# Splitting one VectorE addition into four, each behind its own gather, in a graph network's second edge stage

### What is the reference?

```python
h = jnp.maximum(_layernorm(x, axis=-1), 0.0)
x = x + _L1_gnn_ref(h, edge_index, edge_weight, ...)

def _L1_gnn_ref(h6_all, edge_index, edge_weight, W, b, W1, b1, W2, b2):
    row, col = (edge_index[0], edge_index[1])
    row_sl, col_sl, ew_sl = ...            # the edges and a self-loop on each node
    deg = jax.ops.segment_sum(ew_sl, row_sl, num_segments=N)
    dinv = jnp.where(deg > 0, jax.lax.rsqrt(deg), 0.0)
    norm = dinv[row_sl] * ew_sl * dinv[col_sl]
    xw = h6_all @ W
    msgs = xw[col_sl] * norm[:, None]
    h7 = jax.ops.segment_sum(msgs, row_sl, num_segments=N) + b
    h = jax.nn.relu(h7 @ W1 + b1)
    return h @ W2 + b2
```

### Which lines change?

Each of the four gathers of a quad signals a semaphore of its own (one for each of two slots). The one addition of 128x1024 becomes four of 128x256, each behind its own gather, placed between the counts; the semaphore of the additions counts chunks and not quads. The statistics of the first three chunks stand ahead of the fourth addition, that of the fourth chunk behind it.

```diff
--- before.py
+++ after.py
@@ -291,7 +291,8 @@
         counted = [t[:, :] for t in DS] + [t[:, :, :].rearrange("p a e -> p (a e)") for t in zT]
         UB2 = [[UB4[:, 0:2, :], UB4[:, 2:4, :]],
                [t[:, :, :, :].rearrange("p i c e -> p (i c e)").rearrange("p (i d) -> p i d", d=D) for t in ST]]
-        n_row, n_key, n_c0, n_sc = sems("n_row", 2), sems("n_key", 2), sems("n_c0", 2), sem("n_sc")
+        n_row, n_key, n_sc = sems("n_row", 2), sems("n_key", 2), sem("n_sc")
+        n_c0 = [sems(f"n_c0_{i}", 2) for i in range(Q)]
         (n_x1, n_st, n_mv, n_ve, n_rs, n_nb, n_h, n_cnt, n_en, n_fst, n_idx, n_U, n_UB, n_ht, n_look,
          n_sel, n_norm, n_root, n_turn) = [
             sem("n_" + n) for n in "x1 st mv ve rs nb h cnt en fst idx U UB ht look sel norm root turn".split()]
@@ -572,9 +573,9 @@
                 p = s.off
                 if p < NQ:
                     if p >= 2:
-                        pool.wait_ge(n_x1, p - 1)
+                        pool.wait_ge(n_x1, Q * (p - 1))
                     for i in range(chunks(Step(p))):
-                        gather(C0[p % 2][:, i, :], sums0, node_i[:, Q * p + i, 0:1], last_row, n_c0[p % 2])
+                        gather(C0[p % 2][:, i, :], sums0, node_i[:, Q * p + i, 0:1], last_row, n_c0[i][p % 2])
                 k = p - 2
                 if 0 <= k < NQ:
                     pool.wait_ge(n_UB, k + 1)
@@ -894,25 +895,39 @@
                     n = chunks(a)
 
                     dve.wait_ge(n_row[q], a.turns(2))
-                    for i in range(n):
-                        ins = dve.scalar_tensor_tensor(
+
+                    def count(i):
+                        return dve.scalar_tensor_tensor(
                             counted[i][:, 0:(i + 1) * P], row_s[q][:, 0:(i + 1) * P],
                             src_f[:, bass.ds(a.value(0, Q) + i, 1)], earlier[:, (Q - 1 - i) * P:], ALU.is_equal,
                             ALU.mult, accum_out=cnt2[q][:, i:i + 1])
+
+                    def add(i):
+                        row = kept[:, bass.ds(a.value(0, Q) + i, 1), :]
+                        dve.wait_ge(n_c0[i][q], a.turns(2))
+                        dve.tensor_tensor(row, row, C0[q][:, i:i + 1, :], ALU.add).then_inc(n_x1, 1)
+
+                    def spread(i):
+                        return dve.bn_stats(st[q][:, i, :], kept[:, bass.ds(a.value(0, Q) + i, 1), :]
+                                            .rearrange("p a d -> p (a d)"))
+
+                    count(0)
+                    ins = count(1)
+                    add(0)
+                    if n == Q:
+                        count(2)
+                        add(1)
+                        ins = count(3)
+                        add(2)
                     ins.then_inc(n_cnt, 1)
-                    if a.reg is None and a.off == NQ - 1:
-                        dve.wait_ge(n_c0[q], 16 * Q * (a.off // 2) + 16 * n)
-                    else:
-                        dve.wait_ge(n_c0[q], a.turns(2, 16 * Q))
-                    dve.tensor_tensor(quad(kept, a, slice(None)), quad(kept, a, slice(None)), C0[q][:, 0:n, :],
-                                      ALU.add).then_inc(n_x1, 1)
                     dve.wait_ge(n_sel, a.value(1))
                     dve.tensor_tensor(quad(norm, a), quad(found, a), quad(ew_f, a), ALU.mult).then_inc(n_norm, 1)
-                    pass_on(dve, (n_x1, a.value(1)))
-                    for i in range(n):
-                        ins = dve.bn_stats(st[q][:, i, :], kept[:, bass.ds(a.value(0, Q) + i, 1), :]
-                                           .rearrange("p a d -> p (a d)"))
-                    ins.then_inc(n_st, 1)
+                    pass_on(dve, (n_x1, a.value(0, Q) + n - 1))
+                    for i in range(n - 1):
+                        spread(i)
+                    add(n - 1)
+                    pass_on(dve, (n_x1, a.value(0, Q) + n))
+                    spread(n - 1).then_inc(n_st, 1)
                     dve.wait_ge(n_cnt, a.value(1))
                     dve.scalar_tensor_tensor(fst2[q][:, 0:n], cnt2[q][:, 0:n], 0.5, quad(off_s, a), ALU.is_lt,
                                              ALU.mult).then_inc(n_fst, 1)
```

### What did one profiled run look like?

The page is one execution under the profiler, slowest core; times in us unless marked ns, Lnnn a source line. Parts: engine busy times, 40 slices in busy tenths (PEclk is TensorE's granted clock), DMA queues, the critical chain, the costliest instruction groups (busy, mean ns, idle before and its releaser), DMA issues.

```text
span 1832.7 us, 29028 instructions
## 1 busy us (share of the span) xinstructions
PE 1613.2 (88%) x6406; PEld 1102.1 (60%) x6406; DVE 1419.0 (77%) x5552; ACT 1128.3 (62%) x2142; POOL 1229.1 (67%) x864
## 2 busy tenths in 40 slices
PE   6999999999999927667666089999999999999998
PEld 3556666666666615445444056666676666666666
DVE  8887877777777449777775688888888888888873
ACT  2335666666666402222222389889888989988884
POOL 5325888888887458888887766666666666666650
PEclk9999999999999968887887589999999999999999
DMA  9998666666666736655555789999999999999971
GB/s 375 417 417 325 163 201 185 183 183 197 188 183 174 203 76 115 120 110 107 112 115 114 168 210 268 264 270 272 268 270 273 267 267 270 269 264 266 271 225 77
DMA packets 148029, 398.73 MB, mean 218 GB/s; under 512 B 20144, under 2 KB 56756, under 8 KB 147974
## 3 DMA queue, kind: packets, MB, share of 16 engines
q1 hardware_dynamic: 88038, 278.61, 43.7%
q0 software_dynamic: 56416, 115.46, 33.3%
q10 hardware_dynamic: 3520, 4.07, 0.7%
HBM read 217.84 MB, written 180.23 MB: 217 GB/s over the span
## 4 chain that ended last, share of the span: by engine, by line
PE 35%; POOL 27%; DMA 17%; DVE 11%; issue 7%; SPq 1%; POOLq 0%; ACT 0%; DVEq 0%; ACTq 0%
DMA out_dram<-cg 13%; POOL sums_dram L503 9%; PE bank L1263 8%; POOL kept L600 8%; POOL b_rs L499 5%; PE bank L1256 4%; PE bank L1305 4%; PE bank L1270 4%; POOL cg L507 4%; DVE cg L980 4%; PE bank L1379 3%; PE bank L1368 3%; DMA sums_dram<-ub,sidx 2%; PE bank L1244 2%; PE bank L1202 2%
## 5 line engine op out<-in xcount | busy, mean ns | idle before, releaser
L1379 PE MATMUL bank<-w_sb,kept 128*128 128x256 f32 x1568 | 354.3, 379 | 0.0
L1368 PE MATMUL bank<-kept,w 128*128 128x512 f32 x784 | 354.0, 595 | 0.0
L600 POOL TENSOR_TENSOR kept<-kept 128x1024 f32<-128x1024 f32 x98 | 232.2, 2370 | 178.1 <-DVE cg L980 178.1
L1379 PEld LDWEIGHTS bank<-w_sb,kept 128*128 128x128 f32 x1568 | 298.6, 190 | 81.2 <-issue 46.3
L1332 PE MATMUL bank<-cg,en 128*128 128x256 f32 x386 | 132.6, 488 | 137.8 <-ACT cg L1133 78.9
L499 POOL TENSOR_TENSOR b_rs<-b_ve,minus_half 128x8 f32<-128x8 f32 x102 | 210.6, 2065 | 28.7 <-DVE b_ve L997 28.7
L1368 PEld LDWEIGHTS bank<-kept,w 128*128 128x128 f32 x784 | 142.2, 191 | 141.3 <-issue 141.3
L1171 ACT ACTIVATE kept<-kept,b_nb,b_rs 128x256 f32<-128x256 f32 x392 | 202.2, 589 | 21.5 <-DVE b_nb L970 21.5
L1161 ACT ACTIVATE kept<-kept,b_nb,b_rs 128x256 f32<-128x256 f32 x392 | 202.3, 589 | 10.2 <-DVE b_nb L970 10.2
L503 POOL DMA_INDIRECT sums_dram<-ub,sidx x96 | 163.0, 1698 | 54.7 <-issue 27.0
L1332 PEld LDWEIGHTS bank<-cg,en 128*128 128x128 f32 x386 | 94.6, 252 | 170.6 <-issue 152.8
(11 more groups left out here) (179 smaller groups left out, 3356.1 us busy)
## 6 DMA issues: line engine op xcount, KB each, us to landing
sums_dram<-cg SPq DMA_DIRECT2D x196, 512.0 KB, 11.9
kept<-in_x_dram SPq DMA_DIRECT2D x97, 512.0 KB, 5.9
kept<-sums_dram POOLq DMA_DIRECT2D x97, 512.0 KB, 10.0
cg<-sums_dram SPq DMA_DIRECT2D x97, 512.0 KB, 8.5
out_dram<-cg SPq DMA_DIRECT2D x97, 512.0 KB, 10.0
row_k<-keys_dram SPq DMA_DIRECT2D x24, 256.0 KB, 4.4
row_s<-in_src_dram SPq DMA_DIRECT2D x24, 256.0 KB, 4.0
row_d<-in_dst_dram SPq DMA_DIRECT2D x41, 128.0 KB, 3.6
```

What stands on the lines that cost most here:

```text
L600: pool.tensor_tensor(X1[k.slot(8)], X[k.slot(4)], H[k.slot(2)], ALU.add).then_inc(g_xh, 1)
L1368: ins = pe.matmul(bank[:, 2 + m, :], w01[:, c, m * P:(m + 1) * P], hT[k.slot(2)][:, c * GN:(c + 1) * GN], start=(c == 0), stop=(c == KC - 1))
L1379: ins = pe.matmul(to, rT[k.slot(2)][:, c * GN + j * P:c * GN + (j + 1) * P], w2_sb[:, c, :], start=False, stop=(c == KC - 1), skip_group_c ...
```

### How long did it take before?

| | |
|---|---|
| median of 3 runs | 1832.52 us |
| profiled execution, its own time | 1834.3 us |
| its span in the profile | 1832.7 us |
| TensorE (PE) busy | 1613.2 us, 88% |
| VectorE (DVE) busy | 1419.0 us, 77% |
| GpSimd (POOL) busy | 1229.1 us, 67% |
| ScalarE (ACT) busy | 1128.3 us, 62% |

### What did the forecast say?

The prediction took GpSimd's issues to pace the second layer's edge stage. Shorter holds of second scatters (9 us) and the head made 10.5 us, less one for new overlaps: 1823 us, range 1815 to 1833.

### Did it help?

Faster: a run takes 1.1% less time than it did.

| | before | after |
|---|---|---|
| median | 1833.17 us (4 runs, 1829.36 to 1833.86) | 1813.21 us (4 runs, 1812.45 to 1814.31) |
| span of the profiled execution | 1832.7 us | 1812.2 us |
| VectorE busy | 1419.0 us | 1424.0 us |
| GpSimd busy | 1229.1 us | 1214.8 us |

The ratio of after to before is 0.9891 (95% interval 0.9876 to 0.9907): 20.0 us less, 1.1% faster. VectorE works 5 us more, GpSimd 14 us less.

What follows compares the result with a forecast made beforehand.

Steps and rivals of the forecast that it cites:

- a shorter VectorE chain is worth nothing in the steady stage: Second layer's edge stage: GpSimd sets the pace and VectorE idles 2.84 us before its addition, so shortening its chain gains nothing.
- the hold lasts about as long as the rest of the addition: Second scatter of a quad, started during VectorE's addition: held for about the rest of that addition less 0.1 us.
- quarters of it hold less: Second scatter: a quarter-size addition, estimated at 0.42 us, holds it at most 0.3 us; the 0.73 us become 0.1 to 0.3.
- steady term: Second scatters of about 20 quads in the edge stage: 0.45 us saved in each, 9 us, 12 at best.
- new overlaps: Allowance against the gains for VectorE instructions newly meeting GpSimd's issues: one us taken off.
- The new holds that the forecast put as its risk: Additions and counts starting just ahead of issues: four 0.3 us holds replace one of 0.73; 20 quads cost 10 us, 1842 us.
- The head: Edge stage's start, GpSimd's 7.67 us wait for the first product: earlier additions and statistics save an estimated 1.5 us, once.
- the later stages move along unchanged: Stages after the second layer's edge stage, filled by TensorE: they shift along with no gain of their own.

### Why was the prediction right in kind and too small in size?

**The main cause.** GpSimd's issues of indirect DMAs set the pace of this stage, eight a quad, and VectorE's addition of 128x1024 was holding the second scatter of nearly every quad: 2.29 us instead of 1.56. The change cut the addition into quarters, and the quarters now fall where they hold little. Over 20 quads the second scatters went from 44.0 to 31.7 us, and the stretch from 277.6 to 263.3, which is 14.3 of the 20.5 us between the profiled executions. Cutting the addition into four, with nothing moved ahead, took the kernel to 1816.68 us from 1834.76 on the same chip, and the 20 quads to 266.3 us, 11.3 of the 14.3.

**That a shorter VectorE chain is worth nothing in the steady stage: right.** With two statistics of dead work added ahead of the whole addition the kernel took 1821.69 us instead of 1834.76, since the addition then started behind the scatter. With all four statistics put back behind the last addition of the changed kernel the 20 quads took 263.7 us, with the change as it is 263.3.

**That the hold lasts about as long as the rest of the addition, and that quarters of it hold less: right.** With four additions back to back a scatter that started among them took 1.57 us. The Trainium skill, "SBUF — State Buffer", section "Who interferes with whom", says that a VectorE instruction with two inputs from SBUF contends with a GpSimd instruction that reads SBUF, and that the one that starts second waits for the other's end. For a scatter that starts second the traces agree: it took 2.29 us with 0.85 us of the addition to run, and 1.56 us at nearly the same overlap with the addition replaced by a sum of the same length (1.22 us) that reads one input. For an addition that starts second they do not: quarters that began 0.35 us into a scatter of 1.56 us took 0.41 us, no longer than elsewhere. The same section tells of a probe in which a tensor_tensor did not stall a DMA; here it held the issue of an indirect DMA in 17 of the 20 quads, by 0.73 us at 908.79. In both points the measurement decides.

**The size of the steady term: wrong, too small.** The forecast was 9 us, 12 at best, by leaving each second scatter a remaining hold of 0.1 to 0.3 us out of 0.73, in 20 quads; less 1 us for new overlaps that is 8. Its 0.45 us a quad lies at the low end of the 0.43 to 0.63 that these holds leave. Measured were 14.3. The second scatter alone gave 12.3. It was held in 17 of the 20 quads, not in all, so the count was a little high; but 12.8 us of hold (what lies above 1.56 us a scatter) became 0.5, about 0.02 us a quad where some 0.28 was left standing, for the fourth addition starts after the scatter's start (909.01 against 908.66, 922.24 against 921.55) and holds nothing. The three statistics ahead of it, 1.08 us, are not what it takes: with all four put behind the last addition the second scatters came to 31.5 us, too, with the fourth addition over, or all but over, when the scatter starts, or starting just behind it. The other issues, for which the forecast had no gain, gave a further 2: gathers 3 and 4 lost 2.7 us (four gathers that had met a count, at 1.51 to 1.52 us, now take 1.01) and scatter 4 lost 1.7, while scatter 1 gained 1.7 and gathers 1 and 2 gained 0.5. The new holds that the forecast put as its risk, additions and counts that start just ahead of an issue, are in the 1.7 of scatter 1: an addition that started 0.08 us ahead of it made it 1.83 us long, and a count that started 0.24 us ahead, at 827.07, made it 1.87. They were real, and a seventh of what they replaced.

**The head: the chain as forecast, with more on top.** The forecast was 1.5 us; the head got 2.5 shorter. The chain up to ScalarE's normalization gave 1.56 of it: that began 12.68 us after the stage's first gather before, and 11.12 us after it now. With all statistics put behind the last addition it began after 12.24 us, so 1.1 of the 1.56 come from the statistics' place and 0.4 from the earlier additions. The other 0.9 lie in TensorE's join. TensorE had sat idle for about 30 us and began at the lower of its two clock levels (granted clock 0.50, 1.2 GHz); the fourth group of matmuls still ran at that level before and took 1.06 us, and ran at the higher one (1.00, 2.4 GHz) now and took 0.60. No part of the change explains this: with the addition only cut into four, the statistics where they were, that group took 0.60 us as well, and from the normalization to the first scatter it was 9.83 us, beside 10.62 before and 9.71 with the change; with the whole addition delayed by more work the group took 0.59. The forecast's 1.5 us for the chain came out, and the head's further 0.9 are luck.

**What was left out.** The end of the stage got 2.2 us shorter, and the last stage 1.0, and the stage began 0.5 earlier. The forecast had the later stages move along unchanged. Of the end, 1.0 us is the same hold: its second scatters took 6.25 us in all instead of 7.22, the first of them 1.56 instead of 2.30. The rest is mostly a wait for the scatters to land, 3.84 us before and 2.33 after. It is not explained by a part of the change: the end took 51.05 us before, 48.81 with the change, 46.81 with the addition cut alone, where that wait is absent, and 51.36 with the change less the early statistics, where it is 4.68. Why that landing is early or late was not tried. Over the profiled executions of all six kernels the last stage took from 816.0 to 820.7 us and the edge stage began between 659.9 and 662.4, so the 1.0 and the 0.5 can't be put down to the change.

Together: 14.3 for 8, 2.5 for 1.5, and 3.7 for nothing. The median, 1813.21 us, lies 1.8 us below the range of 1815 to 1833, and the sum, 20 us, is twice the 9.5 that were forecast. The step that failed is the steady term: a remaining hold of some 0.28 us a quad was charged to the second scatter, which the last addition no longer meets, and about 0.02 us remained.

### What carries over to other kernels?

Where GpSimd's DMA issues set the pace, compare the durations of equal issues: one that is longer in each round has met something, and the VectorE instruction that was running at its start names it. Then cut that instruction, let it start after the issue, or give it one input from SBUF less; each of the three took the second scatter's hold away here, or nearly all of it, and one did so with more work. One matrix as input is not by itself a safeguard: such an operation still made fourth scatters 0.17 us longer. When the gain of such a move is forecast, place the new instructions on the timeline beside each issue's start and charge only those that begin ahead of it.

### What did the runs show of the hardware?

An indirect DMA's issue on GpSimd that starts 0.38 us into a VectorE addition of two SBUF inputs takes 2.29 us; 0.42 us into a reduction of the same length with one input, or among statistics, it takes 1.56. Where an instruction held an issue in the middle of the stage, the issue lost the rest of that instruction less about 0.12 us: 0.73 with 0.85 to run (an addition), 0.50 with 0.62 (a count of 128x512), 0.17 with 0.30 (a TENSOR_SCALAR of 128x384 with one matrix as input). An addition of 128x256 that starts 0.35 us into a scatter loses nothing, it takes its 0.41 us. The hold belongs to the single instruction: among four that follow one another without a gap the issue took 1.57 us. That GpSimd gets in between them was open before the run. Nor was it expected that an order in time as small as 0.1 us decides: an addition 0.08 us ahead of an issue made it 1.83 us long, one 0.04 us behind the same issue of the next quad left it at 1.63.
